# Token statistics of the other batches: by turned rows, or by squared channels and one-column products

**Trace summary.** One profiled execution on the slowest core, in us unless ns is written; L12 is line 12 of the kernel. 1 busy time (PEld: TensorE's weight loads), 2 busy tenths in 40 slices (PEclk: granted clock), 3 DMA queues, 4 the chain that ended last, 5 costly groups with the idle time before them and its releaser, 6 DMA issues.

```text
span 178.3 us, 3409 instructions; the slowest of 8 cores (175.3 to 178.3 us)
## 1 busy us (share of the span) xinstructions
PE 145.3 (82%) x1262; PEld 121.7 (68%) x1264; DVE 137.6 (77%) x284; ACT 97.9 (55%) x197; POOL 110.7 (62%) x108
## 2 busy tenths in 40 slices
PE   0065006966999989999999999999999999999882
PEld 0065006866999979999999998785336666888620
DVE  5699989999999847876346999986889569357662
ACT  5999995989998249284022444337544320020540
POOL 5499999998999505999809950644793286010100
PEclk9999555999999999999999999999999999999965
DMA  4988000000000000469967599827700000000023
GB/s 63 277 210 271 9 4 2 4 0 4 0 4 0 4 0 4 125 185 245 210 180 181 127 279 205 207 78 183 170 0 4 0 0 0 0 4 2 0 113 122
DMA packets 8736, 15.49 MB, mean 87 GB/s; under 512 B 3024, under 2 KB 4304, under 8 KB 8720
## 3 DMA queue, kind: packets, MB, share of 16 engines
q1 hardware_dynamic: 8720, 15.27, 32.3%
HBM read 11.08 MB, written 1.05 MB: 68 GB/s over the span
## 4 chain that ended last, share of the span: by engine, by line
PE 62%; ACT 8%; DVE 3%; issue 2%; POOL 1%; DVEq 0%; ACTq 0%
PE bank L1152 8%; PE bank L1122 6%; PE bank L1177 4%; PE bank L1176 4%; PE bank L1178 4%; PE bank L1144 4%; PE bank L1301 4%; PE bank L1302 4%; PE bank L1303 4%; ACT dec L573 3%; PE bank L1277 2%; PE bank L1330 2%; ACT x_t L582 2%; PE bank L1320 2%; PE bank L1217 2%
## 5 line engine op out<-in xcount | busy, mean ns | idle before, releaser
L376 POOL TENSOR_TENSOR w_lo<-raw,w_hi 128x1024 fp32r<-128x1024 f32 x16 | 37.7, 2381 | 13.6 <-ACT w_hi L622 13.5
L1122 PE MATMUL bank<-g_re,e_re 64*128 64x128 f32 (+1 forms) x256 | 28.2, 285 | 16.0 <-DVE g_im L820 12.3
L1122 PEld LDWEIGHTS bank<-g_re,e_re 64*128 64x128 f32 x256 | 22.3, 196 | 17.2 <-issue 13.0
L1122 PE MATMUL bank<-g_im,e_im 64*128 64x128 f32 (+1 forms) x256 | 27.5, 279 | 0.0
L1122 PEld LDWEIGHTS bank<-g_im,e_im 64*128 64x128 f32 x256 | 22.2, 195 | 0.0
L843 DVE BATCH_NORM_STATS2 bst<-bank 128x6 f32<-128x512 f32 x20 | 12.8, 689 | 9.4 <-PE bank L1144 8.6
L622 ACT ACTIVATE w_hi<-raw 128x1024 fp32r<-128x1024 f32 x16 | 16.5, 1052 | 6.0 <-DMA raw<-w_q 6.0
L1176 PE MATMUL bank<-xt_hi,w_hi 128*128 128x256 f32 x64 | 18.8, 294 | 0.0
L1177 PE MATMUL bank<-xt_lo,w_hi 128*128 128x256 f32 x64 | 18.1, 283 | 0.0
L1178 PE MATMUL bank<-xt_hi,w_lo 128*128 128x256 f32 x64 | 18.1, 283 | 0.0
L504 POOL TENSOR_SCALAR_AFFINE_SELECT p_t<-p_t 128x1024 f32<-128x1024 f32 x8 | 8.7, 1092 | 13.2 <-ACT p_t L678 13.2
(11 more groups left out here) (186 smaller groups left out, 389.0 us busy)
## 6 DMA issues: line engine op xcount, KB each, us to landing
raw<-w_q SPq DMA_DIRECT2D x8, 512.0 KB, 6.6
raw<-w_out SPq DMA_DIRECT2D x8, 512.0 KB, 5.3
q_stack<-q_hi SPq DMA_DIRECT2D x16, 128.0 KB, 2.8
q_stack<-q_lo SPq DMA_DIRECT2D x8, 128.0 KB, 2.7
out<-h SPq DMA_DIRECT2D x4, 256.0 KB, 2.1
c_all<-c_in SPq DMA_DIRECT2D x1, 640.0 KB, 6.8
wkv<-w_kv SPq DMA_DIRECT2D x1, 512.0 KB, 8.1
bo_all<-bo SPq DMA_DIRECT2D x1, 512.0 KB, 4.1
```

Source lines behind the costliest of these rows:

```text
L376: ops.tensor_tensor(w_lo[:, n % KD, :], raw[n % SLOTS][:, :], w_hi[:, n % KD, :].bitcast(F32), ALU.subtract)\
L1122: ins = mm(bank[u * 2 + h][:, cols], e1[c % E1_BUFS][rows, i, :], gt[u][rows, cols], start=first, stop=not first, skip_group_check=True)
```

**Timings so far.**

| | us |
|---|---|
| median of 3 runs | 179.12 (179.12 to 179.18) |
| profiled execution, its own time | 180.22 |
| span of its slowest core | 178.3 |
| spans of all cores | 175.3 to 178.3 |
| TensorE busy, in the span | 145.3 |
| VectorE busy | 137.6 |
| ScalarE busy | 97.9 |
| GpSimd busy | 110.7 |

**Task.**

```python
def _layernorm(x, axis=-1, eps=1e-05):
    m = jnp.mean(x, axis=axis, keepdims=True)
    v = jnp.var(x, axis=axis, keepdims=True)
    return (x - m) / jnp.sqrt(v + eps)
...
    h = _L0_tok_ref(..., 1024)
    h = h + _L0_attn_ref(_layernorm(h, axis=-1), ...)
...
    b, t, d = x.shape
    q = jnp.dot(x, Wq).reshape(b, t, H, HD).transpose(0, 2, 1, 3)
    kv = jnp.dot(x, Wkv).reshape(b, t, G, 2, HD).transpose(2, 3, 0, 1, 4)
    k, v = (kv[:, 0], kv[:, 1])
```

**Modification.** The transposes of the eight other batches and their `bn_stats` are gone. After its product is done, ScalarE squares a batch of `x_t` in place; VectorE sums the squares over the eight channel blocks into one 128x128 tile, and a product of that tile with a column of ones gives the sum of squares of each token (eight such products, behind the second query projection). The weights `wkv` are centred once, by their column mean, and get two more columns of ones, so each key and value product has 130 columns and the column of ones gives the token sums. The products of the batches lie in banks 0, 1 and 3, three, three and two to a bank. The correction of the products by `colsum` is gone, and the passes that scale them run once for each of the three banks.

```diff
+KVW = NB * 2 * HD
+KVC = KVW + 2
+KV_GROUPS = [(0, slice(0, 3)), (1, slice(3, 6)), (3, slice(6, KVB))]
+SQUARES_AT = (3, 2 * KVC)
...
-            for n in range(SLOTS + 1):
-                weight_high(n)
+
+            def squares(b):
+
+                act.wait_ge(kv_raw, b + 1)
+                a.activation(x_t[:, :, b, :], x_t[:, :, b, :], ACT.Square).then_inc(squared, 1)
+
+            weight_high(0)
+            weight_high(1)
+            squares(0)
+            weight_high(2)
+            squares(1)
+            squares(2)
+            weight_high(3)
 
             for n in range(2 * NB):
                 b, half = n // 2, n % 2
                 act.wait_ge(normed_turned, n + 1)
                 a.activation(xt_hi[:, half * 4:half * 4 + 4, b * T:(b + 1) * T],
                              bank[4 + n][:, :].rearrange("p (k t) -> p k t", k=4), ACT.Copy).then_inc(normed_high, 1)
-            for n in range(SLOTS + 1, KD):
-                weight_high(n)
+            weight_high(4)
+            squares(3)
+            squares(4)
+            weight_high(5)
+            squares(5)
+            squares(6)
+            weight_high(6)
+            squares(7)
+            weight_high(7)
...
+            dve.wait_ge(wkv_loaded, 16)
+            dve.wait_ge(colsum_kept, 1)
+            stt(wkv[:, :, 0:KVW], bcast(colsum[:, :], 1, KD), -1.0 / D, wkv[:, :, 0:KVW], ALU.mult, ALU.add)\
+                .then_inc(weights_centred, 1)
...
-            def kv_statistics(n):
-                dve.wait_ge(other_turned, n + 1)
-                statistics(n // 2, n % 2, bank[KVBANK[n % 2]][:, :]).then_inc(other_stats, 1)
+            def add_squares(b):
+
+                dve.wait_ge(squared, b + 1)
+                v.tensor_reduce(token_squares(b), x_t[:, :, b, :].rearrange("p k t -> p t k"), AX.X, ALU.add)\
+                    .then_inc(squares_added, 1)
+
+            def kv_means(at, gs):
+
+                n = gs.stop - gs.start
+                return bank[at][:, 0:n * KVC].rearrange("p (g c) -> p g c", c=KVC)[:, :, KVW]
+
+            def kv_moments():
+
+                dve.wait_ge(squares_summed, KVB)
+                for at, gs in KV_GROUPS:
+                    k = ch.mark(ts(bmv[:, gs, 0], kv_means(at, gs), 1.0 / D, None, ALU.mult))
+                at, col = SQUARES_AT
+                k2 = ch.mark(ts(bvr[:, 0, 0:KVB], bank[at][:, col:col + KVB], 1.0 / D, EPS, ALU.mult, ALU.add))
+                ch.wait(k)
+                ch.link(tt(bvr[:, 2, 0:KVB], bmv[:, 0:KVB, 0], bmv[:, 0:KVB, 0], ALU.mult))
+                ch.link(tt(bvr[:, 0, 0:KVB], bvr[:, 0, 0:KVB], bvr[:, 2, 0:KVB], ALU.subtract))
+                ts(bvr[:, 0, 0:KVB], bvr[:, 0, 0:KVB], EPS, None, ALU.max).then_inc(variances_ready, 1)
...
-            for b in range(KVB):
-                for n in STATS_AFTER[b]:
-                    kv_statistics(n)
-                if b == T2_AFTER:
-                    for n in range(2 * NB):
-                        half = n % 2
-                        dve.wait_ge(normed_high, n + 1)
-                        part = (slice(None), slice(half * 4, half * 4 + 4), slice(n // 2 * T, (n // 2 + 1) * T))
-                        tt(xt_lo[part], bank[4 + n][:, :].rearrange("p (k t) -> p k t", k=4), xt_hi[part].bitcast(F32),
-                           ALU.subtract).then_inc(normed_low, 1)
-
-            for n in STATS_AFTER[KVB] + STATS_AFTER[KVB + 1]:
-                kv_statistics(n)
+            for b in range(T2_AFTER):
+                add_squares(b)
+            for n in range(2 * NB):
+                half = n % 2
+                dve.wait_ge(normed_high, n + 1)
+                part = (slice(None), slice(half * 4, half * 4 + 4), slice(n // 2 * T, (n // 2 + 1) * T))
+                tt(xt_lo[part], bank[4 + n][:, :].rearrange("p (k t) -> p k t", k=4), xt_hi[part].bitcast(F32),
+                   ALU.subtract).then_inc(normed_low, 1)
+            for b in range(T2_AFTER, KVB):
+                add_squares(b)
+
...
 
-            dve.wait_ge(other_stats, 2 * KVB)
-            moments(0, KVB)
-            ch.link(ts(bmv[:, 0:KVB, 0], bmv[:, 0:KVB, 0], -1.0, None, ALU.mult))
+            kv_moments()
+            copy_bf(1)
             dve.wait_ge(rstd_ready, 2)
-            dve.wait_ge(colsum_kept, 1)
-            dve.wait_ge(kv_raw, KVB)
-            width = NB * 2 * HD
-            copy_bf(1)
-            for b in range(KVB):
-                raw_kv = bank[b // 4][:, b % 4 * width:(b % 4 + 1) * width]
-                ch.mark(stt(raw_kv, colsum[:, :], bmv[:, b, 0:1], raw_kv, ALU.mult, ALU.add))
-            ch.wait()
-
-            def tokens_of(x, h):
-
-                mid = bank[h][:, :].rearrange("p (g b x w) -> p b x g w", g=KVB // 2, b=NB, x=2)
-                gs = slice(h * KVB // 2, (h + 1) * KVB // 2)
-                return tt(kv_tok[:, :, x, gs, :], mid[:, :, x, :, :], bcast(bcast(bvr[:, 1, gs], 1, NB), 3, HD), ALU.mult)
-
-            for h in range(2):
-                tokens_of(0, h).then_inc(keys_normed, 1)
-            for h in range(2):
-                mid = bank[h][:, :].rearrange("p (g c) -> p g c", g=KVB // 2)
-                gs = slice(h * KVB // 2, (h + 1) * KVB // 2)
+
+            def tokens_of(x, at, gs):
+
+                n = gs.stop - gs.start
+                raw_kv = bank[at][:, 0:n * KVC].rearrange("p (g c) -> p g c", c=KVC)[:, :, 0:KVW]\
+                    .rearrange("p g (b x w) -> p b x g w", b=NB, x=2)
+                return tt(kv_tok[:, :, x, gs, :], raw_kv[:, :, x, :, :], bcast(bcast(bvr[:, 1, gs], 1, NB), 3, HD), ALU.mult)
+
+            for at, gs in KV_GROUPS:
+                tokens_of(0, at, gs).then_inc(keys_normed, 1)
+            for at, gs in KV_GROUPS:
+                n = gs.stop - gs.start
+                raw_kv = bank[at][:, 0:n * KVC].rearrange("p (g c) -> p g c", c=KVC)
                 for b in range(NB):
-                    tt(k_rep[:, b, gs, :, :], bcast(mid[:, :, b * 2 * HD:b * 2 * HD + HD], 2, STACK),
+                    tt(k_rep[:, b, gs, :, :], bcast(raw_kv[:, :, b * 2 * HD:b * 2 * HD + HD], 2, STACK),
                        bcast(bcast(bvr[:, 1, gs], 2, STACK), 3, HD), ALU.mult).then_inc(keys_repeated, 1)
-            for h in range(2):
-                tokens_of(1, h).then_inc(values_normed, 1)
-
-            dve.wait_ge(other_turned, 2 * KVB)
+            for at, gs in reversed(KV_GROUPS):
+                tokens_of(1, at, gs).then_inc(values_normed, 1)
 
...
-            def kv_rows(n):
-
-                if n >= 2:
-                    pe.wait_ge(other_stats, n - 1)
-                for k in range(4):
-                    ins = nc.tensor.transpose(bank[KVBANK[n % 2]][:, k * P:(k + 1) * P],
-                                              x_t[:, n % 2 * 4 + k, n // 2, :], ident[:, :])
-                ins.then_inc(other_turned, 1)
-
-
-            for b in range(KVB):
-                dst = bank[b // 4][:, b % 4 * width:(b % 4 + 1) * width]
-                for k in range(KD):
-                    ins = mm(dst, x_t[:, k, b, :], wkv[:, k, :], start=k == 0, stop=k == KD - 1)
-                ins.then_inc(kv_raw, 1)
-                for n in STATS_AFTER[b]:
-                    kv_rows(n)
-                if b == T2_AFTER:
-
-                    pe.wait_ge(own_kept, 2 * NB)
-                    for n in range(2 * NB):
-                        pe.wait_ge(own_normed, n + 1)
-                        for k in range(4):
-                            cols = slice((n % 2 * 4 + k) * P, (n % 2 * 4 + k + 1) * P)
-                            ins = nc.tensor.transpose(bank[4 + n][:, k * P:(k + 1) * P], x_norm[:, n // 2, cols],
-                                                      ident[:, :])
-                        ins.then_inc(normed_turned, 1)
+            def normed_rows():
+
+                pe.wait_ge(own_kept, 2 * NB)
+                for n in range(2 * NB):
+                    pe.wait_ge(own_normed, n + 1)
+                    for k in range(4):
+                        cols = slice((n % 2 * 4 + k) * P, (n % 2 * 4 + k + 1) * P)
+                        ins = nc.tensor.transpose(bank[4 + n][:, k * P:(k + 1) * P], x_norm[:, n // 2, cols],
+                                                  ident[:, :])
+                    ins.then_inc(normed_turned, 1)
+
+            pe.wait_ge(weights_centred, 1)
+            for at, gs in KV_GROUPS:
+                for b in range(gs.start, gs.stop):
+                    col = (b - gs.start) * KVC
+                    for k in range(KD):
+                        ins = mm(bank[at][:, col:col + KVC], x_t[:, k, b, :], wkv[:, k, :], start=k == 0, stop=k == KD - 1)
+                    ins.then_inc(kv_raw, 1)
+                    if b == T2_AFTER:
+                        normed_rows()
 
...
+            def sum_squares(b):
+
+                at, col = SQUARES_AT
+                pe.wait_ge(squares_added, b + 1)
+                mm(bank[at][:, col + b:col + b + 1], token_squares(b), ones[:, 0:1], start=True, stop=True)\
```

(42 more changed lines are left out.)

**Outcome.** The kernel now needs 1.1% more time.

| | before | after |
|---|---|---|
| median of the comparison, us | 179.15 | 181.11 (180.86 to 183.19, 4 runs) |
| ratio after / before | | 1.011, 95% interval 1.0073 to 1.0147 |
| profiled execution, its own time | 180.22 | 181.02 |
| span of the slowest core | 178.3 | 179.3 |
| spans of all cores | 175.3 to 178.3 | 172.1 to 179.3 |

The kernel became 1.1% slower. The list of cores already tells most of it: six cores gained, two lost, and the metric is the slowest. This is the list of after (span, mean granted TensorE clock).

A forecast was written before the change was run, and what follows sets the result against it. TensorE was taken to set the pace from the first key and value product through the query projections: 7.3 us removed, 0.2 and 0.9 us added, net 6.2 us; 179.1 - 6.2 + 0.1 = 173.0 us, range 172.1 to 174.9.

The forecast's parts named there:

- the stages behind the change: Stages after the query projections: keep their length and only start earlier; 0.1 us allowed for small waits at the keys.
- The removal: TensorE chain: eight kv_rows pairs, 64 transposes, leave; 8 x 0.87 + 0.38 = 7.3 us less.
- two more columns: TensorE's key and value products: two columns beyond 128 in each add 0.2 us over eight batches.
- The one-column products: TensorE: eight added products at 0.11 us each, each with its own weight load, 0.9 us in all.
- the gain on TensorE: First key and value product to end of query projections: removed minus added work, net 6.2 us less.
- VectorE's reductions: VectorE: eight reductions replace sixteen statistics, about 1.2 us each, as long as the pair they replace.
- The rival of 3.9 us a reduction: VectorE: stride of 1,280 elements makes reductions cost 3.9 us, delaying query_low some 12 us; about 185 us; slower 0.03.
- The centring: VectorE: one pass over 1,024 elements, about 1.2 us, fits its idle 2.33 us before group_sel.
- ScalarE's squares: ScalarE: eight squares of about 1 us each, with 7.24 us idle before the first q_hi.
- the 3.4% that was forecast: Whole kernel: time was to fall from 179.1 us to 173.0 us.
- the right mechanism: First key and value product to end of query projections: TensorE sets the pace; what leaves its queue leaves the time.

The follow-up runs named there:

- the kernel with the sums spread: The changed kernel with its eight one-column products set singly among the products of the second and third projection, tables left early: 183.57 us, ratio 1.0187.

**Why the prediction was wrong.**

The forecast was 173.0 us, faster with a chance of 0.95; measured was 181.11 us, 1.1% slower.

**The main cause: transfers that had slack lost it.** The forecast said that the stages behind the change keep their length and only start earlier. That step failed: on the two slowest cores of the profiled execution the scores and exponentials behind the projections grew, from 7.99 to 13.53 us on one of them. The change lets queries and keys be ready about 5 us earlier, but not the weight loads ahead of them in the one DMA queue, since GpSimd frees their places at its old pace: the first w_out load was issued 0.9 us earlier, the last, which stands behind the queries, 4.8 us. On one of these cores the DMA engines' share between 100 and 110 us rose from 0.80 to 1.06, and transfers of the stacked queries landed up to 11.7 us after their issue instead of 3.1. On these two cores TensorE waited 2.0 and 1.7 us for them (0.3 to 0.6 us on three others), and 2.0 and 1.2 us more for ScalarE, which stood at a late weight load (4.5 us on one core); behind that the granted clock was at 0.5 for 10.2 and 6.8 us. Those two cores took 179.3 us, the others 172.1 to 174.6 us. It is shown by moving 1,056 KB of tables that only the end needs behind these transfers: 174.92 us, 0.9754 of the kernel before on the same chip instead of 1.011, and no such wait and no such half-clock stretch on any core. How the loss divides between the late queries, the late weight load and the half clock wasn't tried. The same move in the kernel before changed nothing (ratio 0.9993, 0.997 to 1.0015).

**What should have given it away.** No transfer was among the waits of TensorE before, and the forecast had no term for any. A wait that isn't in the list may be close to being one. The page before had a hint: its DMA row reaches 9 in four slices between 80 and 112 us (a slice is 4.5 us), just where the time was to get shorter.

```profile
DMA  4988000000000000469967599827700000000023
```

**The removal was sized right.** The forecast took 7.3 us for the transposes away and added 0.2 us for two more columns. The stage up to the first projection shrank by 6.48 us on an undisturbed core, and one more pair, 0.87 us, stood behind it; together 7.35 us. The two columns cost nothing that shows: a batch took 1.79 us with 128 columns and with 130.

**The one-column products were sized too small.** The forecast put eight at 0.9 us, one weight load and 0.11 us each. Each is two instructions, and the block took 2.12 us with a wait of 0.26 us for the last reduction. The forecast's own row showed it: the 1.79 us of a batch are sixteen instructions for eight products, so 0.11 us is half a product, and eight whole ones come to 1.8 us. So the gain on TensorE was 5.17 us, not 6.2.

**A cost of the clock wasn't forecast.** Behind the block the granted clock fell to 0.5 for 3.4 us on six of eight cores, which cost 1.5 us on one core against another without the fall. With the products spread singly between the large ones, no core showed it. Spread alone, with the tables left where they were, the kernel took 183.57 us, as TensorE then waited for the stacked queries on six cores; with the tables late as well, it took 173.9 us.

**VectorE's reductions took 2.02 us each, not 1.2.** The forecast scaled a reduction of 512 elements out of a bank. The one here reads 1,024 elements from x_t with a stride of 1,280. The Trainium skill (VectorE: DVE Perf Modes, The perf-mode tier table) says that tensor_reduce has no faster mode than its base rate; at the 0.96 GHz that the page works with, 1,024 elements would be an estimate of 1.07 us, and the trace shows nearly twice that. It cost little: TensorE waited 0.26 us for the last one. The rival of 3.9 us a reduction didn't happen. The centring took 1.23 us and fitted into VectorE's gap, and ScalarE's squares took 1.07 us each, as forecast.

**The sum of the parts.** With the tables late and the products spread, the kernel took 173.9 us against 179.7 us on the same chip, 3.0% less by the ratio, near the 3.4% that was forecast. It needed two edits that the forecast didn't have. Ahead of the transfers the forecast had the right mechanism and one term, the one-column products, at less than half its size; what the shorter stage set off behind them wasn't looked at.

**What to carry to other kernels.**

Before an early stage is made shorter, list the transfers that later stages wait for, with their issue, their landing and the share of the DMA engines up to then: a stage that starts 5 us earlier needs its data 5 us earlier, and whatever another engine paces stays where it was. Put loads that only the end needs behind those that the middle needs, even while they cost nothing. Where the metric is the slowest core, look at all cores: six of eight gained 2.2 to 4.4 us in the profiled execution here, and the result was a loss.

**What the runs showed of the hardware.**

A block of sixteen instructions with one column each, 1.9 us of them with 0.26 us of idle time, was followed by a fall of the granted clock to 0.5 for 3.4 us on six of eight cores. TensorE counted as busy for 2.74 of the 3 us that hold the block. The other two cores ran the same block with the same idle time and kept their clock, and with the tables late only three of eight cores showed the fall, so the block alone doesn't decide it. The same instructions set singly between products of 256 columns, without the idle time, were followed by no fall on any core in two kernels. Whether the few columns or the short idle time brings the fall wasn't tried apart. The Trainium skill (TensorE: Matmul & The Clock Gate, What's actually happening) describes a gate that passes full or half clock by how busy the array has been; the trace agrees that there are only these two levels.

Waits of 2.9 us in all for the stacked queries and for ScalarE were followed by 6.8 us at half clock on one core of the changed kernel, and by no fall on a core of the kernel with the sums spread (1.5 and 1.4 us).

A product of one float32 column took 0.23 us as two instructions of about 0.12 us, as long as the batches' float32 products of 128 and of 130 columns (1.79 us for eight). Each of the two instructions took as long as a whole product of 256 columns in the projections around them, whose operands are of another type (fp32r).

Why the strided reduction takes 2.02 us, by its stride or by its source in x_t instead of a bank, wasn't tried.
